# A megakernel's attention steps in another order, and a last stage that sums in TensorE's banks

### What does this kernel compute?

```python
# x, ctx: (32, 128, 128) f32; 16 heads of 8
def retention(x):                      # first half of the layer
    Q, K, V = split(x @ Wq), split(x @ Wk), split(x @ Wv)
    G = swish(x @ Wg + bg)
    ret = einsum((Q K^T / sqrt(8)) * Dmask, V)
    return (layernorm(ret, eps=1e-3) * ln_gamma + ln_beta) * G @ Wo + bo
def cross_attention(x, ctx): ...       # softmax attention, keys and values from ctx, then o_w, o_b
def experts(x):                        # 8 experts, top 2 of a router with language weights
    h = gelu(x @ w1[e] + b1[e]);  expert_out[e] = h @ w2[e] + b2[e]
    return sum over the two chosen e of p[e] * expert_out[e]
x = layernorm(x + retention(x))
x = layernorm(x + cross_attention(x, ctx))
x = layernorm(x + experts(x))          # the last stage of the kernel is this sum and layernorm
```

### What was edited?

In the attention's steps each engine keeps its instructions and runs them in another order. On TensorE the transposes of the scores' groups 0 and 1 move, the first ahead of the transposes of `oT_x`, the second behind those of the tails, and the router's rank matmuls move behind two projections. On ScalarE all of `kT` and `qg` are copied ahead of `oT_ret`, the row of stage b6 is written behind it, `ret_ln` and `ret_rstd` follow each other, and the exponentials of groups 0 to 2 come later. On VectorE three of the four maxima and two subtractions come ahead of the statistics of the retention, the division of the cross attention (`den_r`, `tail[:, 1]`) comes behind the bias additions, and the router's instructions are spread in another way.

At the end VectorE multiplies the last three tiles by their gates, and GpSimd only scatters them. In the last stage TensorE sums in the eight PSUM banks, one for each chunk: the residual first, by a matmul with the identity, then both results. Statistics and normalisation read the banks; ScalarE normalises six chunks and VectorE two (3 and 7), and the store of a chunk waits for a semaphore of its own.

The diff, cut to its core (the moves of the router's parts, the semaphores and the store's wait are left out):

```diff
-ACT_ROWS = 3
+DVE_CHUNKS = (3, 7)
+DVE_GATED = 3
...
+                if on(b4):
+                    score_trans(b4, 0)
                 if on(b5):
                     wait(pe, oT_x_ready, b5 + 1)
                     back(T0, oT_x, x_back)
-                if on(b4):
-                    score_trans(b4, 0)
...
-                if on(b4):
-                    score_trans(b4, 1)
...
                 if on(b4):
+                    score_trans(b4, 1)
                     score_trans(b4, 2)
...
+            def x_part(t):
+                mm(bank[t][:], ident_sb[:], x_all[:, TT * t:TT * (t + 1), :].rearrange("p b d -> p (b d)"),
+                   start=True, stop=False)
+            def y_part(t, y, last):
+                return mm(bank[t][:], ident_sb[:], y[:, TT * t:TT * (t + 1), :].rearrange("p b d -> p (b d)"),
+                          start=False, stop=last)
+            pe.wait_ge(x2_kept, B)
+            pe.wait_ge(xtT_ready, TILES)
+            for t in (0, 1):
+                x_part(t)
+            pe.wait_ge(gelu_done, FC * TILES)
+            for t in (2, 3, 4, 5):
+                x_part(t)
+            pe.wait_ge(y_raw_ready, TILES)
+            for t in (6, 7):
+                x_part(t)
+            for t in range(NT):
+                pe.wait_ge(ld_y[t], 32)
+                y_part(t, y1, False)
+                y_part(t, y2, True).then_inc(y_sum, 1)
...
+                if on(b1):
+                    wait(act, proj_qk, b1 + 1)
+                    wait(act, ret_scores, 4 * b1)
+                    act.activation(kT[:], MB[:, S:2 * S], ACT.Copy).then_inc(qk_ready, 1)
+                    for g in range(G):
+                        act.activation(qg[:, g, :], MB[:, 0:S], ACT.Copy, scale=mask_cols[:, g:g + 1]).then_inc(qk_ready, 1)
+                if on(b2):
+                    wait(act, ret_pv, b2 + 1)
+                    act.activation(oT_ret[:], MA[:], ACT.Copy).then_inc(oT_ret_ready, 1)
                 if on(b6):
                     rows_b6, r = row_slot(b6)
                     n = b6 // R4
                     wait(act, row_sent[n % 3], sent(n - 3))
                     act.activation(rows_b6[:, r, :, 0:D], res[:, 1:2, :].to_broadcast([S, 2, D]), ACT.Identity,
                                    scale=res_rstd[:, 1:2], bias=res_shift[:, 1:2]).then_inc(row_ready, 1)
-                if on(b1):
-                    wait(act, proj_qk, b1 + 1)
-                    wait(act, ret_scores, 4 * b1)
-                    act.activation(kT[:], MB[:, S:2 * S], ACT.Copy).then_inc(qk_ready, 1)
-                    query_groups(range(2))
-                if on(b2):
-                    wait(act, ret_pv, b2 + 1)
-                    act.activation(oT_ret[:], MA[:], ACT.Copy).then_inc(oT_ret_ready, 1)
-                if on(b1):
-                    query_groups(range(2, G))
                 if on(b5):
                     wait(act, x_pv, b5 + 1)
...
-                if on(b1):
-                    wait(act, gl_ready, gl_steps(b1))
-                    act.activation(gate_e[:], gl[:, (b1 - 6) % 8, 0:D], ACT.Exp, scale=-1.0).then_inc(gate_e_ready, 1)
                 if on(b2):
                     wait(act, ret_mv_ready, b2 + 1)
                     act.activation(ret_ln[:], ret_mv[:, 1:2], ACT.Ln, bias=eps_ret).then_inc(ret_ln_ready, 1)
-                if on(b4):
-                    exps(0)
                 if on(b2):
                     wait(act, ret_ln_ready, b2 + 1)
                     wait(act, ret_n_ready, b2)
                     act.activation(ret_rstd[:], ret_ln[:], ACT.Exp, scale=-0.5).then_inc(ret_rstd_ready, 1)
                 if on(b1):
+                    wait(act, gl_ready, gl_steps(b1))
+                    act.activation(gate_e[:], gl[:, (b1 - 6) % 8, 0:D], ACT.Exp, scale=-1.0).then_inc(gate_e_ready, 1)
+                if on(b4):
+                    exps(0)
+                if on(b1):
                     wait(act, gate_e_ready, b1 + 1)
                     act.activation(gate_l[:], gate_e[:], ACT.Ln, bias=one).then_inc(gate_l_ready, 1)
-                if on(b1):
                     wait(act, gate_l_ready, b1 + 1)
                     wait(act, gate_s_ready, b1 - 1)
                     act.activation(gate_r[b1 % 2][:], gate_l[:], ACT.Exp, scale=-1.0).then_inc(gate_r_ready, 1)
-                if on(b4):
-                    exps(1)
+                if batch(i - 2) is not None and batch(i - 2) < NB - 1:
+                    gate_pair(batch(i - 2))
                 if batch(i - 1) is not None and batch(i - 1) < NB - 1:
                     gate_exp(batch(i - 1))
...
                 if on(b4):
-                    exps(2)
+                    exps(1)
                 if on(b1):
                     wait(act, ret_scores, 4 * (b1 + 1))
                     wait(act, ret_last_ready, b1)
                     act.activation(ret_raw[:], SC[J - 1][:], ACT.Copy).then_inc(ret_raw_ready, 1)
                 if on(b4):
+                    exps(2)
                     exps(3)
...
+            def normalised(t):
+                act.wait_ge(y_shift_ready, t + 1)
+                for b in range(TT * t, TT * (t + 1)):
+                    r = b - TT * t
+                    act.activation(y1[:, b, :], bank[t][:, r * D:(r + 1) * D], ACT.Identity, scale=y_rstd[:, b:b + 1],
+                                   bias=y_shift[:, b:b + 1]).then_inc(y_ready[t], 1)
...
                 act.wait_ge(y_rstd_ready, t + 1)
-                act.wait_ge(y_shift_ready, t + 1)
-                for b in range(TT * t, TT * t + ACT_ROWS):
-                    act.activation(y1[:, b, :], y2[:, b, :], ACT.Identity, scale=y_rstd[:, b:b + 1],
-                                   bias=y_shift[:, b:b + 1]).then_inc(y_ready, 1)
+                if t >= 1 and t - 1 not in DVE_CHUNKS:
+                    normalised(t - 1)
...
                 if on(b4):
                     softmax_max(1)
-                if n2 is not None:
-                    one_hot(n2)
-                if n2 is not None:
-                    one_hot_sum(n2)
-                if on(b4):
                     softmax_sub(0)
+                    softmax_max(2)
+                    softmax_max(3)
                     softmax_sub(1)
-                    softmax_max(2)
                 if on(b2):
                     wait(dve, ret_back, b2 + 1)
                     v.bn_stats(ret_stats[:], heads(MA[:], 0, DH)).then_inc(ret_stats_ready, 1)
-                if on(b4):
-                    softmax_max(3)
                 if on(b2):
                     wait(dve, ret_stats_ready, b2 + 1)
                     v.bn_aggr(ret_mv[:], ret_stats[:]).then_inc(ret_mv_ready, 1)
-                if on(b5):
-                    wait(dve, x_back, b5 + 1)
-                    v.reciprocal(den_r[:].unsqueeze(2), heads(T0[:], DH, DH + 1)).then_inc(den_ready, 1)
                 if on(b4):
                     softmax_sub(2)
-                if on(b5):
-                    wait(dve, den_ready, b5 + 1)
-                    wait(dve, tail_trans, tails(i - 1))
-                    v.tensor_tensor(tail[:, 1, :].rearrange("p (h d) -> p h d", d=DH), heads(T0[:], 0, DH),
-                                    den_r[:].unsqueeze(2).to_broadcast([S, H, DH]), ALU.mult).then_inc(x_tail_ready, 1)
...
+                if on(b5):
+                    wait(dve, x_back, b5 + 1)
+                    v.reciprocal(den_r[:].unsqueeze(2), heads(T0[:], DH, DH + 1)).then_inc(den_ready, 1)
...
+                if on(b5):
+                    wait(dve, den_ready, b5 + 1)
+                    wait(dve, tail_trans, tails(i - 1))
+                    v.tensor_tensor(tail[:, 1, :].rearrange("p (h d) -> p h d", d=DH), heads(T0[:], 0, DH),
+                                    den_r[:].unsqueeze(2).to_broadcast([S, H, DH]), ALU.mult).then_inc(x_tail_ready, 1)
...
             def output(s, r):
                 wait(dve, down_done, s + 1)
-                wait(dve, y_gated, s - 1)
+                last = s - (TILES - DVE_GATED) if isinstance(s, int) else -1
+                wait(dve, y_gated, s - 1 if last < 2 else TILES - DVE_GATED)
+                wait(dve, y_last_gated, last - 1)
                 v.tensor_tensor(y_raw[r % 2][:], DOWN[r % 2][:, 0:D], w1_cur[r][:, F + FC:WB], ALU.add).then_inc(y_raw_ready, 1)
+                if last >= 0:
+                    wait(dve, y_raw_ready, s + 1)
+                    wait(dve, y_sent[r], 16 * (s // SLOT))
+                    v.tensor_tensor(y_sb[r][:], y_raw[r % 2][:], xt[r][:, D + 1:ROW].to_broadcast([TILE, D]),
+                                    ALU.mult).then_inc(y_last_gated, 1)
...
-            def normalised(t):
+            def shifted(t):
                 dve.wait_ge(y_rstd_ready, t + 1)
                 chunk = slice(TT * t, TT * (t + 1))
                 v.scalar_tensor_tensor(y_shift[:, chunk].unsqueeze(2), y_mv[:, chunk, 0:1], -1.0, y_rstd[:, chunk].unsqueeze(2),
                                        ALU.mult, ALU.mult).then_inc(y_shift_ready, 1)
```

(101 more changed lines are left out.)

### Where does the old version spend its time?

How to read it: one execution, slowest core, us unless ns; L and a number is a source line. 1 busy time by engine, 2 the same in 40 slices (tenths; PEclk the granted TensorE clock), 3 DMA queues, 4 the chain that set the end, 5 groups by cost and what they waited for, 6 DMA issues and landing times. The chain is left out here.

```text
span 611.2 us, 18069 instructions
## 1 busy us (share of the span) xinstructions
PE 497.6 (81%) x5343; PEld 396.8 (65%) x5344; DVE 452.0 (74%) x1475; ACT 428.5 (70%) x1288; POOL 329.7 (54%) x508
## 2 busy tenths in 40 slices
PE   3779999889889989989988988566789999999600
PEld 2456766666666656666656665444689999999500
DVE  2478888988998998998898898873535666665266
ACT  2478888888888788888878886664726666656426
POOL 1444344345545645554555555323757777787760
PEclk9699999999999999999999999995879999999955
DMA  6470000000100100010001000002222222222082
GB/s 222 148 289 20 10 11 19 11 11 19 38 19 18 32 25 18 19 32 24 20 19 37 19 18 17 17 24 53 81 61 65 68 70 68 66 59 77 26 309 103
DMA packets 30953, 34.58 MB, mean 57 GB/s; under 512 B 5608, under 2 KB 24300, under 8 KB 30496
## 3 DMA queue, kind: packets, MB, share of 16 engines
q1 hardware_dynamic: 26496, 25.07, 13.5%
q0 software_dynamic: 4384, 8.60, 4.2%
HBM read 22.49 MB, written 11.61 MB: 56 GB/s over the span
## 5 line engine op out<-in xcount | busy, mean ns | idle before, releaser
L875 ACT ACTIVATE hT<-bank,w_cur 128x128 f32<-128x128 f32 x284 | 80.8, 373 | 60.7 <-PE bank L668 60.6
L751 ACT ACTIVATE y_all<-bank 128x512 f32<-128x512 f32 x128 | 77.4, 605 | 22.2 <-PE bank L529 19.5
L1011 DVE TENSOR_REDUCE mx<-bank 128x4 f32<-128x512 f32 x128 | 86.5, 679 | 4.0 <-PE bank L519 3.9
L1404 POOL DMA_INDIRECT y_by_token<-y_sb,y_ids x71 | 76.6, 1079 | 19.8 <-issue 15.7
L668 PE MATMUL bank<-xtT,w_cur 128*128 128x128 f32 x568 | 80.4, 288 | 4.8 <-DVE xtT L1222 4.3
L1017 DVE TENSOR_TENSOR y_all<-bank,mx 128x512 f32<-128x512 f32 x128 | 82.8, 668 | 0.0
L529 PE MATMUL bank<-ident_sb,y_all 128*128 128x128 f32 x512 | 77.9, 275 | 4.4 <-ACT y_all L751 3.6
L677 PE MATMUL bank<-w_sb,hT 128*128 x568 | 77.1, 281 | 0.7 <-ACT hT L875 0.7
L1007 DVE TENSOR_TENSOR y_all<-bank,y_all 128x512 f32<-128x512 f32 x96 | 62.4, 685 | 20.4 <-PE bank L519 20.4
L668 PEld LDWEIGHTS bank<-xtT,w_cur 128*128 128x128 f32 x568 | 73.9, 203 | 5.3 <-DVE xtT L1222 4.5
L1366 POOL TENSOR_TENSOR ret_m<-ret_n,gate_mul 128x128 f32<-128x128 f32 x32 | 14.6, 456 | 113.7 <-DVE ret_n L1066 113.7
(11 more groups left out here) (155 smaller groups left out, 1073.6 us busy)
## 6 DMA issues: line engine op xcount, KB each, us to landing
xt<-rows_by_expert SPq DMA_DIRECT2D x71, 65.0 KB
y_all<-y_by_token SPq DMA_DIRECT2D x16, 256.0 KB, 5.6
w1b_sb<-in_w1b SPq DMA_DIRECT2D x1, 2576.0 KB, 10.2
xT<-in_x_T SPq DMA_DIRECT2D x32, 64.0 KB, 2.4
ctxT<-in_ctx_T SPq DMA_DIRECT2D x32, 64.0 KB, 2.9
w_sb<-in_w SPq DMA_DIRECT2D x1, 2048.0 KB, 8.1
out<-y_all SPq DMA_DIRECT2D x8, 256.0 KB, 2.0
x_all<-in_x SPq DMA_DIRECT2D x1, 1536.0 KB, 6.5
```

What stands on the lines that cost most here:

```text
L751: act.activation(p_exp[:, u, :], ST[u][:], ACT.Exp, scale=SCALE).then_inc(x_exp, 1)
L875: act.activation(hT[r % HSLOT][:, c, :], UP[r % USLOT][:, c * TILE:(c + 1) * TILE], ACT.Gelu, bias=w1_cur[r][:, F + c:F + c + 1]).then_inc ...
L1011: v.tensor_reduce(mx[:, G * j:G * j + G], SC[j][:].rearrange("p (g s) -> p g s", g=G), AX.X, ALU.max).then_inc(x_max, 1)
L1404: g.indirect_dma_start(y_rows, bass.IndirectOffsetOnAxis(ap=y_ids[r][:, 0:1], axis=0), y_sb[r][:], None, bounds_check=NOWHERE - 1, oob_is_ ...
```

### How fast was the old version?

| | us |
|---|---|
| time, median of 3 runs (lowest to highest) | 615.83 (615.41 to 617.68) |
| the profiled execution | 613.02 |
| its span | 611.2 |
| busy: TensorE | 497.6 (81%) |
| busy: VectorE | 452.0 (74%) |
| busy: ScalarE | 428.5 (70%) |
| busy: GpSimd | 329.7 (54%) |

### What happened to the run time?

New time over old: 0.9372, so faster.

The kernel after the change takes 578.53 us (median of 4; 578.13 to 578.89 for three of them), the one before 616.44 us: a ratio of 0.9372, 95% interval 0.9339 to 0.9405, or 37.9 us less. The range given was 594 to 614 us.

What follows compares the result with a forecast made beforehand. The attention was taken as bound by TensorE and VectorE together and their waits within each step. 615.8 - 7.5 (last stage with gates) - 4.3 (attention) = 604 us, 8 times in 10 between 594 and 614.

Steps and rivals of the forecast that it cites:

- The failed step: Attention steps: the new order was to save 0.12 to 0.15 us a step, 4 to 5 us over some 34 steps.
- VectorE's idle time: Attention steps: waits before decay products, retention's statistics and ret_n, 1.2 us of a step, which the new order attacks.
- TensorE's wait for the copy oT_ret: Attention steps: 17.5 us, 0.73 us of a step, claimed to stay despite the new order.
- the gates on VectorE: End of kernel: three GpSimd multiplications of 0.43 us leave the chain of scatters, with their waits about 1.5 us saved.
- the last stage: Final chunks: ScalarE sets the pace, 2.3 us for six chunks and 0.6 us for two; saves 6 us or so.
- TensorE's sums hidden at the higher clock: Last stage: residual matmuls fill most of TensorE's gap; two matmuls of 0.9 us per chunk stay hidden.
- The other side: Later division and exponentials add 0.3 us a step, 10 us; TensorE at 1.2 GHz eats end's gain: 624 us; slower 0.08.

### Why was the prediction wrong?

The direction was right and the size was not: 12 us were forecast, 37.9 us came (616.44 to 578.53 us), outside the range of 594 to 614 us. The failed step is the one for the attention. A common step below is one without router work, and the 26 steps are the same stretch of the attention in every kernel, from the 6th to the 32nd projection of queries and keys.

**The step that failed.** The prediction said that the new order attacks VectorE's idle time of 1.2 us in a step, but that TensorE's wait for the copy oT_ret (0.73 us of a step) stays, and took for that reason only 0.12 to 0.15 us of a step, 4.3 us in all. It named both moves that mattered, the retention's scores ahead of the second group of transposes and the root right behind its logarithm, but gave them no term of their own. (It also spoke of two maxima put in front of the statistics; three of the four stood there before, and only the last one is new.) That wait did stay: 17.1 us before, 16.5 us after, between 60 and 330 us. It bounded nothing of the gain. Over 26 steps the time fell from 309.98 to 280.79 us, 1.12 us of a step. With the new end alone and the steps as they were, the kernel took 609.78 us against 617.48 us, so some 30 us are the steps'.

**The main cause.** Two paths of nearly equal length join ahead of the query projection of each step (the cross attention's, `q_w` on `x1T`), which overwrites the bank that ret_n, the normalised retention, is computed from. Before the change ret_n ended 0.07 us ahead of that projection. One is TensorE's own program order, with the second group of score transposes in it. The other goes over three engines: statistics on VectorE, logarithm and root on ScalarE, ret_n on VectorE. Between logarithm and root stood the first exponential of the scores, which itself waited for TensorE's transposes of group 0 (0.19 us in a traced step). The change shortens both at once: it takes a common step from 11.46 to 10.53 us, and the pair alone takes it to 10.85 us.

- With the transposes moved alone, nothing was gained: 615.4 us, ratio 0.9987 (0.9952 to 1.0023). TensorE now waited 10.8 us for ret_n between 60 and 330 us, and the query projection began 1.45 us behind the value projection, as before (1.47 us).
- With VectorE's order alone common steps stayed at 11.45 us and the kernel took 613.25 us (ratio 0.9947, 0.9917 to 0.9976): ScalarE gave the root late, behind an exponential that waited for TensorE, and VectorE waited 25.8 us for it.
- With the transposes moved and the path to ret_n shortened (root right behind the logarithm, the last maximum ahead of the statistics, the division later), and all else old, the kernel took 594.5 us against 615.99 us. From the statistics' start to the end of ret_n it was 1.80 us instead of 2.63 us, and the projection began 0.82 us behind the value projection.
- From the changed kernel, the transposes moved back cost 19 us (597.79 us, common steps 11.10 instead of 10.53 us): ret_n then ended 0.85 us ahead of the projection, and TensorE's own order held the step. One exponential of 0.6 us put back between logarithm and root cost some 10 us (589.1 us), of which the steps show 5.4 us: ret_n again ended only 0.06 us ahead of the projection.

So 21.5 of the 30 us come from the pair. The short path to ret_n with the old order of everything else was not run. The kernel with the transposes moved back has that path and every other move, and its common step is 0.36 us below 11.46 us; the other moves take 0.32 us when the pair is there (10.85 to 10.53 us). If they take as much without it, an estimate, the short path alone leaves nearly nothing. The moved transposes do not vanish: they run where TensorE waited for tailT, the copy of the tails (6.5 us before, no such wait after). The rest of the reordering, the first group of transposes ahead of those of oT_x, ScalarE's copies and the spread of the router's parts, takes a common step from 10.85 to 10.53 us; which of these moves does it was not tried one by one. Nor do the runs tell the projection from the scores behind it as the place of the join: the retention's scores also need VectorE's last subtraction, which stands right behind ret_n and ended 0.10 us ahead of them both before the change and with the transposes moved alone.

The Trainium skill's page "PSUM — Partial Sum Buffer", section "Engine vs sequencer instructions", says that matmuls start and complete in program order. This case's trace agrees as far as it goes: with the transposes moved alone, the retention's scores, which do not touch ret_n's bank, started at 159.31 us, behind the projection that had waited 0.49 us for ret_n and started at 158.67 us. It does not isolate the order, as the last subtraction that the scores need ended only at 159.21 us.

**Why the rows before misled.** The waits before the change showed no wait of TensorE for ret_n at all. ret_n was just in time, 0.07 us ahead, since the transposes stood ahead of the projection. A wait list shows the link that came last, not the ones right behind it. In the same way VectorE's waits looked like 1.2 us of slack of which TensorE would allow little. With the new orders VectorE idled 1.5 us instead of 5.1 us in four steps, and the step shrank with it.

The Trainium skill's page "Perfetto Trace Analysis", section "Optimization Strategies", advises to optimise the engines that block the critical path when the matmul engine waits for them. The trace agrees in part: the longest wait of TensorE, for oT_ret, was left as it was (16.5 us), and the gain came from a path on which it had not waited yet.

**The end.** Here the size held roughly and the mechanism in part. The prediction had 1.5 us from the gates on VectorE and 6 us from the last stage, with ScalarE as its pace and TensorE's sums hidden at the higher clock. The new end alone gained 7.5 us (ratio 0.9879, 0.9845 to 0.9913, so 5.4 to 9.6 us). In the traces the stretch behind the last Gelu fell from 38.5 to 33.0 us: the gates gave about 0.9 us (last Gelu to first chunk landed, 11.7 to 10.8 us), the last stage about 4.6 us (first chunk to the end, 26.8 to 22.2 us). Both terms were a little too large by the traces, so that the run gave just the 7.5 us of the sum is partly luck. ScalarE's chunk took 1.96 us, where 2.3 us were forecast, and TensorE kept the clock of 1.00 from 551 to 576 us, its two sums a chunk taking 1.80 us. They were not hidden throughout: the chain that ended last lies on them for 7.19 us, four chunks, and ScalarE sets the pace only behind that.

**The other side.** It was argued that the later division and exponentials might lengthen each step by 0.3 us. They did not: the later division and the later exponentials are part of the kernel that took 594.5 us.

### What carries over to other kernels?

Where several engines run fixed orders, ask of each point where paths join how much later the second path would let it start; moving work out of the first gains only up to there. Before the change that distance was 0.07 us, and a wait list does not show it; the end of the one and the start of the other in the timeline do. A reordering is to be judged as a set: a move worth nothing alone (615.4 us) was worth 19 us when the other path was short. An engine's standing wait elsewhere in the step is no bound on the gain.

### What did the hardware show beyond what was expected?

TensorE's clock can be low while it is busy. In the profiled execution after the change, early in the attention (from, to, length, busy us of TensorE, its weight loads, VectorE, ScalarE, GpSimd, then granted clock, DMA share, GB/s):

```profile
30.00:40.00 10.00, 8.80 (x34) 4.69 (x33) 4.75 (x14) 4.71 (x15) 3.46 (x6) 0.50 0.43 181
40.00:50.00 10.00, 9.19 (x74) 7.28 (x73) 7.29 (x17) 7.00 (x22) 3.06 (x7) 0.64 0.63 231
```

The granted clock was 0.50, the 1.2 GHz level, with TensorE busy 8.80 of 10 us, where the kernel before had 1.00 in the same stretch. Two steps there took 13.77 and 12.30 us against 10.96 and 10.54 us, 4.6 us in all. The traces of the changed kernel with the transposes moved back (0.50) and with the exponential put back (0.67) have a low clock from 30 to 40 us too. The kernel before had its low stretch earlier, 0.50 from 20 to 28 us. Why the stretches differ no run here shows.

At the end, a gap of 2.1 us in TensorE's work was followed by a clock of 1.00 after the change, and by a mean of 0.72 from 584 to 590 us in the kernel with the new end alone, where it fell to 0.50 from 587 us on although TensorE was busy again from 585.31 us. There the sixteen sums took 15.70 us instead of 14.30 us (1.98 and 12.32 us).
